# Decoder layer on one core: the expert routing's threshold search with experts on partitions

## The chip, the cores and the metric

The kernel runs on one core of a Trainium2 chip. The metric is the device time of one execution in microseconds (us); before the change its median over three runs is 3158.69 us (3157.57 to 3160.04). In what follows PE is TensorE, DVE is VectorE, ACT is ScalarE, POOL is GpSimd and SP is SyncE, whose queue issues most of the DMAs.

## What is computed

A decoder layer for 16 sequences of 256 tokens with 512 features: `x` goes through self-attention, cross-attention and a mixture of experts, each on a layer norm of `x` and each added to `x`. The change is in the mixture alone:

```python
flat_x = x.reshape(T, D)                                 # T = 4096 tokens, D = 512
shared_sum = _ffn(flat_x, shared_w1, shared_w2)          # every token
aff = sigmoid(flat_x @ gate_w + expert_bias)             # (4096, 7)
_, topk_idx = top_k(aff, 2)                              # each token chooses 2 of 7 experts
mask = (topk_idx[:, :, None] == arange(7)).any(axis=1)
score = where(mask, aff, -1.0).T
_, sel_idx = top_k(score, capacity)                      # each expert keeps its best 585 tokens
kept = take_along_axis(mask.T, sel_idx, axis=1)
w = where(kept, take_along_axis(aff.T, sel_idx, axis=1), 0.0)
out = vmap(_ffn)(flat_x[sel_idx], routed_w1, routed_w2)
routed_sum = zeros_like(flat_x).at[sel_idx].add(out * w[:, :, None])
return shared_sum + routed_sum
```

## The kernel before

The stages follow one another with a barrier between them: self-attention, cross-attention, `shared_and_route`, `routed_experts`. Each engine has its own instruction list, and semaphores order them (`wait_ge` waits, `then_inc` counts up). Every engine works through its list in order, so whatever stands behind a waiting instruction waits too.

`shared_and_route` has 4096 tokens as 32 tiles of 128 (`NT`), tokens on partitions. It runs in five parts.

- The norms (lines 1606 to 1767 on each engine): 8 groups of 4 tiles. DVE takes the moments and the reciprocal root of a group (`norm_of`, lines 1715 to 1728), ACT writes the normed rows and copies the transposed tiles out of PSUM (`gates`, line 1639), PE transposes the tiles and multiplies them with the gate weights (lines 1934 to 1948). The raw weights of the shared expert, `r1` and `r2`, lie in rows of `xn3` that belong to groups 6 and 7, so they are split into a high and a low part between groups 3 and 4: ACT writes the high parts (line 1661), DVE the low parts (line 1735), and ACT waits for these (line 1662) before it goes on with group 4. DVE's list has four groups, then the split, then four groups.
- The ranking (lines 1775 to 1790, DVE): for each token the experts that beat an expert are counted, an expert with rank under 2 is chosen, and the chosen affinities are the scores. All arrays are token tile by expert.
- The search (lines 1803 to 1826): the 585th best score of every expert is found as a 30-bit pattern, two bits a round, in 15 rounds. `try_bit` compares the 224 scores of each partition with three candidates (3 instructions) and sums the results by candidate and expert (1 reduce over 768); PE sums over partitions by a product with ones (`count_tokens`, line 1962), and `take_bit` forms the next candidates (5 instructions on 24 numbers). The rounds are woven into the first five of the 16 batches of the shared expert (`batch_of`), three in a batch: after the batch's start, after `hidden(now, 0)`, and before the last `norm_t`.
- The places (lines 1859 to 1905 on DVE, 2000 to 2009 on PE): tokens over the threshold and tokens equal to it are marked, prefix sums over all tokens give each kept token its slot, twice (`places`): first among the ties, then among the kept ones. A prefix sum is two products on PE (with a triangle and with ones), and five doubling steps on DVE. Then the slots of the first and the second expert of each token are taken apart. PE's batches go on behind its last wait, DVE's behind the whole.
- Eleven more batches of the shared expert, during which POOL issues 64 indirect DMAs that scatter the tokens to their slots in `xg` (line 1918). SP stores each batch and loads the first expert's rows once all are sent.

A batch on PE: products for gate and up of the first half (24 matmuls of 256 columns), a count if searching, four transposes for the next batch, the same 24 for the second half, a count, 12 matmuls of 512 columns with four transposes in between, and a count.

Of the kernel before, what the change touches and what calls it, by code (L numbers as in the profile page):

```python
# [6 lines left out]
F32 = mybir.dt.float32  # L7
# [8 lines left out]
P = 128  # L16
# [1484 lines left out]
def shared_and_route(nc, x2, gate_w, bias, w1, w2, low_tri, slot_base, token_ids, ident_in, xg, out, first, ident):  # L1501
# [8 lines left out]
    BITS, DIGIT, LINKS = 30, 2, 6  # L1510
# [5 lines left out]
    with ExitStack() as ctx:  # L1516
# [12 lines left out]
        def parts(name, shape):  # L1529
# [16 lines left out]
        W = [P, NT, EP]  # L1546
        spare = first.xin[:].rearrange("p t d -> p (t d)")
        rank, chosen, score, tied, kept, place, tot, cum, pick, tmp = (
            spare[:, n * NT * EP:(n + 1) * NT * EP].rearrange("p (t e) -> p t e", e=EP) for n in range(10))
        logits, aff = sb("logits", W), sb("aff", W)  # L1550
        over3 = sb("over3", [P, TRIED, NT, EP])
        beats, over = [over3[:, n, :, :] for n in range(2)], over3[:, 2, :, :]
        scan = [sb(f"scan{n}", W) for n in range(2)]
        by_expert = "p (e t) -> p e t"
        score_t = scan[0][:].rearrange("p t e -> p (t e)").rearrange(by_expert, e=EP)
        tried_t = over3[:].rearrange("p k t e -> p k (t e)").rearrange("p k (e t) -> p k e t", e=EP)
        base, ids = sb("base", [P, EP]), sb("ids", [P, NT, 1])
        cnt, need = sb("cnt", [P, EP]), sb("need", [P, EP])
        cnt3, passed = sb("cnt3", [P, TRIED, EP]), sb("passed", [P, TRIED, EP])
        bits, cand = (sb(n, [P, TRIED, EP], I32) for n in ("bits", "cand"))  # L1560
        thr, add = (sb(n, [P, EP], I32) for n in ("thr", "add"))
        ones, tri = sb("ones", [P, P]), sb("tri", [P, P])
        dest, has, at = (sb(n, [P, 2, NT]) for n in ("dest", "has", "at"))
# [7 lines left out]
        pre_ps, tot_ps = x_ps[:, 0:NT * EP], x_ps[:, NT * EP:2 * NT * EP]  # L1571
# [13 lines left out]
        counted, total_mm, sums_in, sums_mm = sem("counted"), sem("total_mm"), sem("sums_in"), sem("sums_mm")  # L1585
        sums_read, routed, sent = sem("sums_read"), sem("routed"), sem("sent")
        ids_in, aff_kept, stored = sem("ids_in"), sem("aff_kept"), sem("stored")
# [50 lines left out]
        def _(act):  # L1638
# [62 lines left out]
            act.activation(xn3[:, :, D:D + E], aff[:, :, 0:E], ACT.Copy)  # L1701
# [7 lines left out]
        def _(v):  # L1709
# [21 lines left out]
            with v.Fori(0, SPLIT_AT) as i:  # L1731
                norm_of(i)
# [3 lines left out]
            with v.Fori(SPLIT_AT, PAIRS) as i:  # L1736
                norm_of(i)
# [8 lines left out]
            def used(a):  # L1746
                return a[:, :, 0:E]

            def wide(a, n=NT):

                return a[:, 0:E].rearrange("p (o e) -> p o e", o=1).to_broadcast([P, n, E])

            for a in (rank, score, kept, tied, over3, cnt, cnt3):
                v.memset(a[:], 0.0)
            v.memset(ones[:], 1.0)
            v.memset(thr[:].bitcast(F32), 0.0)
            for k in range(TRIED):
                last = v.memset(bits[:, k, :], (k + 1) << (BITS - DIGIT))
            link(last)
            v.wait_ge(const_in, 48)  # L1760
            v.wait_ge(logit_mm, NT // G)
            v.tensor_tensor(logits[:], count_ps[:, 0:NT * EP].rearrange("p (t e) -> p t e", e=EP),
                            eb[:].rearrange("p (o e) -> p o e", o=1).to_broadcast(W), ALU.add).then_inc(logits_out, 1)
# [11 lines left out]
            for e in range(E):  # L1775
                one = aff[:, :, e:e + 1]
# [116 lines left out]
            for e in range(1, E):  # L1893
                link(v.tensor_tensor(cum[:, :, e:e + 1], cum[:, :, e - 1:e], kept[:, :, e:e + 1], ALU.add))
# [517 lines left out]
```

## Time and profile before

| | us |
|---|---|
| median of the runs | 3158.69 |
| the profiled execution | 3161.6 |
| its span, first to last instruction | 3159.8 |
| `shared_and_route`, inside the span | 2666.8 to 2972.7 |
| its norms | 2672.9 to 2747.3 |
| its ranking | 2753.7 to 2762.1 |
| five batches with the search | 2753.9 to 2830.9 |
| places | 2830.9 to 2855.0 |
| eleven batches without the search | 2844.8 to 2966.2 |
| `routed_experts` | 2972.7 to 3159.8 |

The stage is found by its lines, and each row above is the first or last start of the lines named in the section before. Busy shares over the whole span are PE 95%, DVE 68%, ACT 51%, POOL 22%; the stage has to be read by itself, since its parts have different limits. "PEclk" is the granted TensorE clock as a share of full speed.

### The profile page before, as it was taken

The page shows a single profiled execution, that of the slowest core. Times are in us where ns is not written, and L with a number is a line of the kernel's source. Part 1 is how long each engine was busy: PE and PEld are TensorE (multiplying, and loading weights), DVE is VectorE, ACT ScalarE, POOL GpSimd, SP SyncE. Part 2 cuts the span into 40 slices and gives each one's busy share as a digit, 9 for nine tenths or more (in the row PEclk, how much of TensorE's full clock was granted, in tenths as well). Part 3 has the DMA queues.
Part 4 walks back from the last instruction along what each step waited for, and adds up shares of the span by engine and source line. Part 5 has one row for each costly group of instructions (what it writes and reads, how often), then busy time and mean ns, then how long its engine had stood idle before and what let it go on. Part 6 is the DMA issues. An engine that isn't in the chain of part 4 may idle for free. (4 is left out here: it accounts for less than half of the span.)

```text
span 3159.8 us, 59872 instructions
## 1 busy us (share of the span) xinstructions
PE 2986.2 (95%) x19718; PEld 2654.9 (84%) x19718; DVE 2146.4 (68%) x6566; ACT 1615.6 (51%) x4368; POOL 698.9 (22%) x738
## 2 busy tenths in 40 slices
PE   5999999999999998799999999999999997779898
PEld 4898898989988897688888898888888886368797
DVE  5666666666666666687878778787877786584333
ACT  4444444444444444455555555555555554523354
POOL 1000000000000000333333333333333331006366
PEclk9999999999999999899999999999999998889999
DMA  3000200000000002000000000000000002503376
GB/s 137 21 20 20 73 20 20 20 20 20 25 35 20 20 20 100 24 27 27 27 27 23 17 27 27 27 18 21 27 27 27 27 27 95 192 34 122 116 177 148
DMA packets 87412, 149.67 MB, mean 47 GB/s; under 512 B 10526, under 2 KB 24350, under 8 KB 86864
## 3 DMA queue, kind: packets, MB, share of 16 engines
q1 hardware_dynamic: 77216, 132.31, 12.0%
q0 software_dynamic: 10160, 16.93, 2.5%
q8 instruction: 16, 0.26, 0.0%
q14 instruction: 20, 0.16, 0.0%
HBM read 97.81 MB, written 60.70 MB: 50 GB/s over the span
## 5 line engine op out<-in xcount | busy, mean ns | idle before, releaser
L1000 ACT ACTIVATE raw<-raw,b_top 128x256 f32<-128x256 f32 x518 | 259.4, 502 | 248.0 <-DVE b_top L1140 248.0
L555 POOL TENSOR_TENSOR a_res<-a_res,a_bp 128x512 f32<-128x512 f32 x32 | 41.0, 1282 | 1111.5 <-DVE a_pr L460 1111.5
L1283 POOL TENSOR_TENSOR b_qp_lo<-raw,b_qp_hi 128x256 fp32r<-128x256 f32 x130 | 95.2, 733 | 799.5 <-ACT raw L982 799.5
L1006 ACT ACTIVATE b_pt_hi<-b_t_ps 128x512 fp32r<-128x512 f32 x258 | 154.3, 598 | 208.1 <-PE b_t_ps L1403 208.1
L351 ACT ACTIVATE a_pr<-a_pr,a_top 128x128 f32<-128x128 f32 x259 | 104.1, 402 | 282.4 <-DVE a_top L450 282.4
L1140 DVE CUSTOM_DVE_ANT_0 raw<-b_s_ps,b_mask 128x256 f32<-128x256 f32 x518 | 198.4, 421 | 71.3 <-PE b_s_ps L1393 67.1
L104 PE MATMUL b_o_ps<-b_wvo_hi,b_z_hi 128*128 128x512 f32 x512 | 210.4, 411 | 1.6
L104 PE MATMUL a_o_ps<-a_wp_hi,a_y_hi 128*128 128x512 f32 x512 | 204.2, 399 | 0.0
L106 PE MATMUL a_o_ps<-a_wp_hi,a_y_lo 128*128 128x512 f32 x512 | 202.5, 396 | 0.0
L105 PE MATMUL a_o_ps<-a_wp_lo,a_y_hi 128*128 128x512 f32 x512 | 202.3, 395 | 0.0
L106 PE MATMUL b_o_ps<-b_wvo_hi,b_z_lo 128*128 128x512 f32 x512 | 201.9, 394 | 0.0
L105 PE MATMUL b_o_ps<-b_wvo_lo,b_z_hi 128*128 128x512 f32 x512 | 200.7, 392 | 0.0
L1155 DVE TENSOR_TENSOR b_pt_lo<-b_t_ps,b_pt_hi 128x512 fp32r<-128x512 f32 x258 | 177.3, 687 | 27.8 <-ACT b_pt_hi L1006 25.4
L1151 DVE TENSOR_TENSOR raw<-raw,b_rinv 128x512 f32<-128x512 f32 x259 | 182.7, 705 | 8.9
L104 PE MATMUL a_s_ps<-a_kt_hi,a_q_hi 128*128 128x128 f32 (+1 forms) x518 | 164.8, 318 | 0.5 <-DVE a_top L450 0.5
L1403 PE MATMUL b_t_ps<-b_ident,raw 128*128 128x128 f32 x1032 | 157.4, 275 | 6.5 <-DVE b_pt_lo L1155 2.7
L441 DVE SCALAR_TENSOR_TENSOR a_q_lo<-a_x_ps,a_bd,a_q_hi 128x256 fp32r<-128x256 f32 x130 | 62.9, 484 | 139.0 <-ACT a_q_hi L345 139.0
L104 PE MATMUL a_q_ps<-a_xt_hi,a_wd_hi 128*128 128x256 f32 x520 | 146.5, 282 | 10.0 <-issue 10.0
L345 ACT ACTIVATE a_q_hi<-a_x_ps,a_bd 128x256 fp32r<-128x256 f32 x130 | 61.6, 474 | 182.9 <-PE a_x_ps L106 182.9
L1403 PEld LDWEIGHTS b_t_ps<-b_ident,raw 128*128 128x128 f32 x1032 | 119.0, 140 | 40.3 <-issue 21.0
L457 DVE RECIPROCAL a_rinv<-a_rsum 128x2 f32<-128x2 f32 x259 | 42.8, 165 | 161.1 <-ACT a_pr L353 161.1
L104 PE MATMUL b_s_ps<-b_kt_hi,b_q_hi 128*128 128x256 f32 x518 | 148.6, 287 | 1.0 <-DVE b_top L1140 1.0
(373 smaller groups left out, 11088.8 us busy)
## 6 DMA issues: line engine op xcount, KB each, us to landing
e_xin<-xg SPq DMA_DIRECT2D x8, 1300.0 KB, 9.7
b_xin<-x SPq DMA_DIRECT2D x18, 512.0 KB, 4.0
b_ctr<-in_ctx_t SPq DMA_DIRECT2D x18, 512.0 KB, 4.7
xg<-s_zeros SPq DMA_DIRECT2D x7, 1300.0 KB, 16.3
a_xin<-in_x SPq DMA_DIRECT2D x17, 512.0 KB, 3.2
a_res<-in_x SPq DMA_DIRECT2D x16, 512.0 KB, 4.0
x<-a_res SPq DMA_DIRECT2D x16, 512.0 KB, 2.7
raw<-x SPq DMA_DIRECT2D x16, 512.0 KB, 3.6
```

Source lines behind the costliest of these rows:

```text
L104: pe.matmul(out, lhs[0], rhs[0], start=first, stop=False)
L105: pe.matmul(out, lhs[0], rhs[1], start=False, stop=False)
L106: return pe.matmul(out, lhs[1], rhs[0], start=False, stop=last)
L351: act.activation(pr[n][:, 0:P], pr[n][:, 0:P], ACT.Exp, bias=top[n][:, 0:1], scale=-1.0, accum_out=rsum[n][:, 0:1])
L441: v.scalar_tensor_tensor(q[h % 2][1][:], q_ps[h % 2][:, 0:S], bd[:, head:head + 1], q[h % 2][0][:].bitcast(F32), ALU.add, ALU.subtract).th ...
L1000: last = act.activation(pr[n][:, t, :], pr[n][:, t, :], ACT.Exp, bias=top[n][:, t:t + 1], scale=-1.0, accum_out=rsum[n][:, t:t + 1])
L1006: act.activation(pt[0][:, :, h % 2, :], t_ps[:].rearrange("p (k t) -> p k t", k=ST), ACT.Copy).then_inc(pt_hi, 1)
L1140: last = v.tensor_tensor_reduce(out=pr[n][:, t, :], in0=s_ps[:, t * S:(t + 1) * S], in1=mask[:, t, :], scale=-scale, scalar=3e38, op0=ALU.add,
L1151: v.tensor_tensor(pr[n][:], pr[n][:], inv, ALU.mult).then_inc(p_norm, 1)
L1155: v.tensor_tensor(pt[1][:, :, h % 2, :], t_ps[:].rearrange("p (k t) -> p k t", k=ST), pt[0][:, :, h % 2, :].bitcast(F32), ALU.subtract).th ...
L1283: g.tensor_tensor(qp[1][:], qplain[:], qp[0][:].bitcast(F32), ALU.subtract).then_inc(qp_lo, 1)
L1403: last = pe.transpose(t_ps[:, at:at + P], pr[n][:, t, k * P:(k + 1) * P], ident[:])
```

## The change

The arrays of the routing are laid out expert by token tile. The weight split moves behind group 5 on DVE; on ACT the high parts stay behind group 3, and the wait for the low parts moves behind group 5.

The ranking compares the experts at distance d in one instruction, six in all, and adds and subtracts the results into `net` in twelve chained steps. PE transposes the scores (two transposes ahead of its first batch, behind a wait for them), so that a partition holds the scores of one expert for 16 groups of tiles, and DVE copies the result to `flipped`. A round of the search is then three compares of 256 scores with one candidate per partition, each of which also writes its sum; the product that sums over partitions uses `same`, which joins the partitions of one expert, and `take_bit` has 3 numbers a partition instead of 24.

For the places, the threshold is transposed back on PE, ties and scores over it are marked in one array of 512, and one scan over the token tiles of each expert, with a restart at each, and two products of 512 columns into one PSUM bank give both prefix sums. The slots come from a minimum and a maximum over experts.

Instructions that only set constants are added ahead of the logits. DMAs are as before.

```diff
-            with v.Fori(0, SPLIT_AT) as i:
+            with v.Fori(0, PAIRS - 1) as i:
                 norm_of(i)
             for n, (raw, w) in enumerate(weights):          # DVE: the low parts
...
-            with v.Fori(SPLIT_AT, PAIRS) as i:
+            with v.Fori(PAIRS - 1, PAIRS) as i:
                 norm_of(i)
...
             for raw, w in weights:                          # ACT: the high parts
                 act.activation(w[0][:], raw, ACT.Copy).then_inc(w_hi, 1)
+            for g in range(2 * SPLIT_AT, NT // G - 2):
+                gates(g)
             act.wait_ge(w_lo, len(weights))
-            for g in range(2 * SPLIT_AT, NT // G):
+            for g in range(NT // G - 2, NT // G):
                 gates(g)
...
+            for d in range(1, E):
+                last = v.tensor_tensor(beats[d - 1], aff[:, 0:E - d, :], aff[:, d:E, :], ALU.is_ge)
+            link(last)
+            for d in range(1, E):
+                link(v.tensor_tensor(net[:, d:E, :], net[:, d:E, :], beats[d - 1], ALU.add))
+                link(v.tensor_tensor(net[:, 0:E - d, :], net[:, 0:E - d, :], beats[d - 1], ALU.subtract))
+            link(v.tensor_tensor(chosen[:, 0:E, :], net[:, 0:E, :], wide(limit[:, 0:E]), ALU.is_lt))
+            v.scalar_tensor_tensor(score_e[:, 0:E, :], aff[:, 0:E, :], LEAST_SCORE, chosen[:, 0:E, :], ALU.max,
+                                   ALU.mult).then_inc(scored, 1)
+            v.tensor_copy(cand[:], bits[:])
+            v.wait_ge(flip_mm, 1)
+            link(v.tensor_copy(flipped, flip_ps))
...
                 for n in range(TRIED):
-                    least = cand[:, n, 0:E].bitcast(F32).rearrange("p (e o) -> p e o", o=1).to_broadcast([P, E, NT])
-                    last = v.tensor_tensor(tried_t[:, n, 0:E, :], score_t[:, 0:E, :], least, ALU.is_ge)
-                last.then_inc(search, 1)
-                v.wait_ge(search, val(PER * LINKS, k * LINKS + 1 + SEED))
-                v.tensor_reduce(cnt3[:], tried_t, AX.X, ALU.add).then_inc(counted, 1)
+                    last = v.tensor_scalar(tried[:, n, :], flipped, cand[:, n:n + 1].bitcast(F32), None, ALU.is_ge,
+                                           ALU.add, accum_out=cnt3[:, n:n + 1])
+                last.then_inc(counted, 1)
...
+            v.tensor_scalar(thr_wide, thr[0:EP, :].bitcast(F32).to_broadcast([EP, P]), LEAST_KEPT, None,
+                            ALU.max).then_inc(thr_in, 1)
+            v.wait_ge(thr_mm, 1)
+            least = wide(thr_ps[:, 0:E])
+            v.tensor_tensor(over[:, 0:E, :], score_e[:, 0:E, :], least, ALU.is_gt)
+            v.tensor_tensor(tied[:, 0:E, :], score_e[:, 0:E, :], least, ALU.is_equal).then_inc(flags_in, 1)
+            v.wait_ge(flags_in, 1)
+            v.tensor_reduce(cnt[:, 0:E], over[:, 0:E, :], AX.X, ALU.add).then_inc(over_in, 1)
+            v.tensor_tensor_scan(cum, restart, flags, 0.0, ALU.mult, ALU.add).then_inc(cum_in, 1)
+            v.wait_ge(sums_mm, 1)
+            link(v.tensor_scalar(need[:, 0:E], over_ps[:, 0:E], -1.0, float(CAP), ALU.mult, ALU.add))
+            v.tensor_tensor(net[:, 0:E, :], before_tied[:, 0:E, :], wide(need[:, 0:E]), ALU.min)
+            link(v.tensor_tensor(chosen[:, 0:E, :], before_tied[:, 0:E, :], wide(need[:, 0:E]), ALU.is_lt))
+            v.tensor_tensor(net[:, 0:E, :], before_over[:, 0:E, :], net[:, 0:E, :], ALU.add).then_inc(sums_read, 1)
...
+            v.tensor_reduce(slot[:, 0, :], from_high[:, 0:E, :].rearrange("p e t -> p t e"), AX.X, ALU.min)
+            link(v.tensor_reduce(slot[:, 1, :], from_low[:, 0:E, :].rearrange("p e t -> p t e"), AX.X, ALU.max))
...
+            pe.wait_ge(scored, 1)
+            for k in range(2):
+                last = pe.transpose(flip_ps[:, k * P:(k + 1) * P],
+                                    score[:, k * P // EP:(k + 1) * P // EP, :].rearrange("p t e -> p (t e)"), ident[:])
+            last.then_inc(flip_mm, 1)
             with pe.Fori(0, SEARCHED) as i:
                 batch_of(i, True)
...
+            pe.wait_ge(thr_in, 1)
+            pe.transpose(thr_ps, thr_wide, ident[0:EP, 0:EP]).then_inc(thr_mm, 1)
+            pe.wait_ge(flags_in, 1)
+            pe.matmul(x_ps[:], tri[:], flags, start=True, stop=False)
+            pe.wait_ge(over_in, 1)
+            pe.matmul(over_ps, ones[:], cnt[:], start=True, stop=True)
+            pe.wait_ge(cum_in, 1)
+            pe.matmul(x_ps[:], ones[:], cum, start=False, stop=True).then_inc(sums_mm, 1)
+            pe.wait_ge(sums_read, 1)
             with pe.Fori(SEARCHED, B) as i:
                 batch_of(i, False)
```

## Rows read from the trace of the kernel before

**Rows 1.** Busy time by stretch: stretch, us, busy us of each engine, PEclk, DMA.
```profile
2775.73:2789.06 13.33, 10.89 (x74) 9.55 (x74) 11.88 (x36) 4.92 (x8) 0.00 (x0) 1.00 0.10 39
2828.90:2844.78 15.88, 4.55 (x11) 2.78 (x11) 10.36 (x36) 0.00 (x0) 0.00 (x0) 0.58 0.08 33
2844.78:2862.57 17.79, 13.83 (x69) 12.46 (x70) 12.19 (x39) 3.52 (x7) 5.12 (x5) 0.70 0.09 32
2862.57:2872.79 10.22, 10.07 (x70) 8.70 (x69) 4.33 (x9) 3.63 (x7) 7.78 (x8) 1.00 0.41 150
```

**Rows 2.** Timeline of the norms, ACT then DVE: start, us, engine, line, [idle before].
```profile
2704.76 2.88 ACT L1661 ACTIVATE s_w_hi<-s_xn 128x2048 fp32r<-128x2048 f32 x2
2716.07 2.93 ACT L1643 ACTIVATE s_xn<-s_acc,s_small 128x512 f32<-128x512 f32 x4 [8.44 <-DVE s_small L1727]
2729.63 2.93 ACT L1643 ACTIVATE s_xn<-s_acc,s_small 128x512 f32<-128x512 f32 x4
2735.97 2.93 ACT L1643 ACTIVATE s_xn<-s_acc,s_small 128x512 f32<-128x512 f32 x4
...
2706.73 3.43 DVE L1735 TENSOR_TENSOR s_w_lo<-s_xn,s_w_hi 128x2048 fp32r<-128x2048 f32 x2 [10.18 <-ACT s_w_hi L1661]
```

**Rows 3.** Timeline of the ranking and the first batch, DVE then PE.
```profile
2753.73 0.35 DVE L1782 TENSOR_TENSOR s_over<-s_aff 128x192 f32<-128x192 f32 x1
2762.08 1.00 DVE L1808 TENSOR_TENSOR s_over<-s_scan,s_cand 128x224 f32<-128x224 f32 x3 [0.22 <-DVE s_cand L1790]
...
2753.87 0.58 PE L104 MATMUL s_ps_gt<-s_xt_hi,s_w_hi 128*128 128x256 f32 x1 [1.41 <-DVE s_xt_lo L1767]
2764.12 0.62 PE L1964 MATMUL s_ps_count<-s_cnt,s_ones 128*128 128x24 f32 x2 [4.76 <-DVE s_cnt L1811]
2769.94 0.30 PE L104 MATMUL s_ps_up<-s_xt_hi,s_w_hi 128*128 128x256 f32 x1
```

**Rows 4.** Timeline of the second batch's three rounds, DVE then PE.
```profile
2778.02 0.99 DVE L1808 TENSOR_TENSOR s_over<-s_scan,s_cand 128x224 f32<-128x224 f32 x3 [0.34 <-DVE s_cand L1825]
2779.05 0.95 DVE L1811 TENSOR_REDUCE s_cnt<-s_over 128x24 f32<-128x768 f32 x1
...
2780.06 0.40 PE L1964 MATMUL s_ps_count<-s_cnt,s_ones 128*128 128x24 f32 x2 [1.19 <-DVE s_cnt L1811]
2783.68 0.40 PE L1964 MATMUL s_ps_count<-s_cnt,s_ones 128*128 128x24 f32 x2
2788.47 0.40 PE L1964 MATMUL s_ps_count<-s_cnt,s_ones 128*128 128x24 f32 x2 [1.05 <-DVE s_cnt L1811]
```

**Rows 5.** DVE's instructions by line and shape: count | busy us, mean ns | idle.
```profile
L460 DVE TENSOR_SCALAR a_pr<-a_pr,a_rinv 128x256 f32<-128x256 f32 x259 | 90.2, 348 | 0.0
L1140 DVE CUSTOM_DVE_ANT_0 raw<-b_s_ps,b_mask 128x256 f32<-128x256 f32 x518 | 198.4, 421 | 71.3 <-PE b_s_ps L1393 67.1
L1140 DVE DVE_READ_ACCUMULATOR2_ANT b_top<- 128x1 f32 x518 | 43.2, 83 | 0.0
L1862 DVE TENSOR_REDUCE s_cnt<-s_over 128x7 f32<-128x224 f32 x1 | 0.6, 553 | 0.0
L1789 DVE COPY s_scan<-e_xin 128x256 f32<-128x256 f32 x1 | 0.2, 250 | 0.0
L1894 DVE TENSOR_TENSOR e_xin<-e_xin 128x32 f32<-128x32 f32 x6 | 1.4, 229 | 0.2
```

**Rows 6.** Timeline of the places, their products and the scatter's end, by engine.
```profile
2830.94 0.39 DVE L1860 TENSOR_TENSOR s_over<-e_xin,s_thr 128x224 f32<-128x224 f32 x1
2854.81 0.20 DVE L1904 CAST s_slot_at<-s_at 128x64 uint32<-128x64 f32 x1
...
2683.89 5.64 PE L1945 MATMUL s_ps_y<-e_r,s_wg 128*8 128x512 f32 x8 [0.69 <-ACT e_r L1649]
2834.14 1.06 PE L2008 MATMUL s_ps_x<-e_xin,s_ones 128*128 128x256 f32 x2
...
2936.89 0.97 POOL L1918 DMA_INDIRECT xg<-s_xn,s_slot_at x1 [0.30 <-issue]
```

More of the change, by code:

```diff
@@ L1561, in shared_and_route, with in_spare, by_expert @@
-        thr, add = (sb(n, [P, EP], I32) for n in ("thr", "add"))
+        def in_spare(n, width=1):
+            return spare[:, n * NT * EP:(n + width) * NT * EP]
+        def by_expert(a):
+            return a.rearrange("p (e t) -> p e t", e=EP)
+        flags, cum, restart = in_spare(0, 2), in_spare(2, 2), in_spare(4, 2)
+        score, flipped = in_spare(6).rearrange("p (t e) -> p t e", e=EP), in_spare(7)
+        score_e = score.rearrange("p t e -> p e t")
+        net, chosen = by_expert(in_spare(8)), by_expert(in_spare(9))
@@ L1881, in _ @@
-            places(1, tied)
-            link(v.tensor_scalar(need[:, 0:E], count_ps[:, 0:E], -1.0, float(CAP), ALU.mult, ALU.add))
-            link(v.tensor_tensor(used(tmp), used(place), wide(need[:]), ALU.is_lt))
-            link(v.tensor_tensor(used(tmp), used(tmp), used(tied), ALU.mult))
-            link(v.tensor_tensor(used(kept), used(over), used(tmp), ALU.add))
-            v.sem_inc(sums_in, 1)
-            places(2, kept)
-            link(v.tensor_tensor(used(place), used(place), wide(base[:]), ALU.add))
@@ L1891, in _ @@
-            v.tensor_copy(cum[:, :, 0:1], kept[:, :, 0:1])
-            link(v.memset(cum[:, :, E:EP], 0.0))
-            for e in range(1, E):
-                link(v.tensor_tensor(cum[:, :, e:e + 1], cum[:, :, e - 1:e], kept[:, :, e:e + 1], ALU.add))
-            for s in range(2):
-                link(v.tensor_scalar(used(pick), used(cum), float(s + 1), None, ALU.is_equal))
-                link(v.tensor_tensor(used(pick), used(pick), used(kept), ALU.mult))
-                link(v.tensor_reduce(has[:, s, :], used(pick), AX.X, ALU.add))
-                link(v.tensor_tensor(used(tmp), used(pick), used(place), ALU.mult))
-                link(v.tensor_reduce(dest[:, s, :], used(tmp), AX.X, ALU.add))
@@ new lines, in _ @@
+            link(v.tensor_tensor(chosen[:, 0:E, :], before_tied[:, 0:E, :], wide(need[:, 0:E]), ALU.is_lt))
+            v.tensor_tensor(net[:, 0:E, :], before_over[:, 0:E, :], net[:, 0:E, :], ALU.add).then_inc(sums_read, 1)
+            link(v.tensor_tensor(chosen[:, 0:E, :], chosen[:, 0:E, :], tied[:, 0:E, :], ALU.mult))
+            v.tensor_tensor(net[:, 0:E, :], net[:, 0:E, :], wide(base[:, 0:E]), ALU.add)
+            link(v.tensor_tensor(chosen[:, 0:E, :], chosen[:, 0:E, :], over[:, 0:E, :], ALU.add))
@@ L1905, in _ @@
+            link(v.tensor_tensor(apart[:], slot[:, 1, :], slot[:, 0, :], ALU.subtract))
+            link(v.tensor_scalar(apart[:], apart[:], 2.0 * BIG, 4.0 * BIG, ALU.is_le, ALU.mult))
+            link(v.scalar_tensor_tensor(slot_at[:, 1, :], slot[:, 1, :], -BIG - 1.0, apart[:], ALU.add, ALU.add))
             v.sem_inc(routed, 1)
```

141 lines of the change are left out of this document (56 added, 85 removed).

## Prediction

> **What bounds the kernel now.** I first read the page's forty slices: PE is at nine tenths or more nearly everywhere, and the one stretch with holes is the mixture's, so the change can only pay there. Next the timeline of that stretch, engine by engine, to find its parts; then the busy times of each part, to see who ends it. A batch without the search lasts 10.22 us with PE busy 10.07 of them: PE bounds it. A batch with the search lasts 13.33 with PE busy 10.89 and DVE 11.88: neither is full, a chain between the two bounds it [rows 1]. In the timeline of such a batch PE idles 1.19 us before its first count and 1.05 before its third, each time for DVE, but not at all before the second [rows 4]. In the norms ACT idles 8.44 us for DVE, which idled 10.18 for ACT just before [rows 2]. In the places PE stands still except for short products: from 2828.90 to 2844.78, at a granted clock of 0.58, and the batch after it takes 17.79 us [rows 1], because DVE's list holds the routing until 2855.0 [rows 6]. So four things wait in turn, and each part of the change meets one of them.
>
> **1. The norms.** Before, DVE has done four groups at 2706.73 - 10.18 = 2696.55 and waits for the weights; ACT ends the high parts at 2704.76 + 2.88 = 2707.64 and waits until 2716.07. A group on DVE takes 2716.07 - (2706.73 + 3.43) = 5.9 us, a group on ACT and PE 2735.97 - 2729.63 = 6.34 at full clock [rows 2]. After, DVE goes straight on: group 4 is ready at 2702.5, group 5 at 2708.4, the low parts at 2711.8, groups 6 and 7 at 2717.7 and 2723.6. ACT wants them at 2707.64, 2713.98, 2720.32 and 2726.66: always later, by 2.6 us at the least. The last group thus starts at 2707.64 + 3 x 6.34 = 2726.66 instead of 2735.97: **9.3 us**, less only if a margin is used up (8.3). The memsets and constants added on DVE come after 2723.6, and the logits that DVE next waits for come 9.3 earlier than 2747.3, at 2738; that leaves over 14 us for some 20 short instructions, so they cost nothing.
>
> **2. Ranking and first batch.** From here I keep the old time axis. DVE starts at 2753.73 and reaches the first round at 2762.08, in 8.35 us [rows 3]. New: six compares without waits, about 1.2 us by the 0.35 of the widest; twelve chained steps between 0.35 (192 wide, [rows 3]) and 0.229 (32 wide, [rows 5]), each plus 0.04 for its link, some 3.9; two 224-wide ones, 0.85. Scores are there at 2759.65. Now a new wait: PE holds at `scored`, and its first 24 matmuls are queued behind that. They ran under the ranking before, from 2753.87 to 2764.12 - 4.76 = 2759.36, that is 5.49 us at half clock [rows 3]. After, two transposes (0.6, like the count's 0.62) delay them to 2760.3 and they end at 2765.8; the count comes at 2765.8 instead of 2764.12. DVE has the copy and the round done by 2762.4 and waits. The second 24 matmuls ended at 2770.4 and were at half clock nearly to the end: the first at full rate is at 2769.94, 5.8 us after PE took up work at 2764.12 [rows 3]. After, PE is busy without a break from 2760.3 and I take it that it gets full clock as late after that, near 2766; then the second 24 take 2780.06 - 1.19 - 2775.73 = 3.14 [rows 1, 4] and end at 2769.6, a gain of 0.8; at half clock they would end near 2772.2, a loss of 1.8. The third round's saving (below, 0.89) comes on top: **1.7 us** (-0.9 to 2.2).
>
> **3. Batches 2 to 5.** A round took from 2778.02 to PE's count at 2780.06, 2.04 us [rows 4]. New: three compares that also sum. No row shows a `tensor_scalar` that writes a sum. The nearest are the same shape with a scalar per partition and no sum, 348 ns, and another operation that sums, 421 ns and 83 ns for reading the sum [rows 5]. I take 0.35 each plus 0.10 to the count, 1.15, since three in a row overlap (three of 384 took 0.99 [rows 4]); bounds 0.87 (three of 0.25 plus the way) and 1.61 (three of 504 ns plus the way). The saving is 0.89 (0.43 to 1.17) and counts twice a batch: the second round already lies under PE's matmuls. The narrower `take_bit` I cost at nothing, five instructions that stay near their fixed time. A batch comes to 13.3 - 1.8 = 11.5, still above the 10.22 plus three short counts below which PE would take over. Four batches: **7.1 us** (3.4 to 9.3).
>
> One rule of the Trainium skill bears on this price: "VectorE: DVE Perf Modes", section "The perf-mode tier table", gives fp32 `tensor_scalar` from SBUF twice the rate of `tensor_tensor`. The trace agrees in the plain form (348 ns at 256 wide). Whether the form with a sum keeps it no row shows; if it does, the sum as a whole would be about 2.5 us lower.
>
> **4. To PE's restart.** Counted from 2828.90, where the sixth batch would have started [rows 1]: adds and the last `take_bit` until 2830.94 [rows 6], 2.0 us as before. Then threshold and transpose 0.75, two marks 0.8: 3.6. PE: a product of 512 columns costs 1.41 at half clock with 8 columns of weights (5.64 for four) and 1.06 at 256 columns with 128 [rows 6]; I take 1.75 (1.41 to 2.12), twice, and 0.5 for the small one: 7.7. The scan and the reduce lie under the first product and the small one (2.2 us together); the scan has no row, and I bound it by one pass and two passes of a 512-wide instruction, 0.7 and 1.4, so with 0.5 ahead of it it stays covered; at full clock, with products near 1.0, it could be late by 0.5. Then four DVE instructions, 1.4, and 0.2 to PE: 9.4 instead of 15.88. **6.5 us** (5.0 to 8.5; the upper end has PE at full clock).
>
> Strided views are the other open price: the new code writes the scores, and reads them for both marks, every 32 bytes. The reduce over such a view took 553 ns for 224 elements, the copy of 256 only 250 [rows 5], so the rows differ; 0.16 apiece lies inside the bounds. "Advanced Engine Details and Errata", section "SBUF Cachelines", of the Trainium skill says that accesses which each touch another 16-byte line pay; the reduce agrees, the copy does not, and four such instructions on the path would make the sum 0.6 us smaller.
>
> **5. The sixth batch.** PE takes 24 matmuls, then waits for DVE, which was busy until 2855.0: 17.79 us instead of 10.22 [rows 1, 6]. After, DVE has some eleven short instructions behind PE's restart, 3.5 us, free at 12.8; PE's first 24 end between 12.5 and 14.9. No wait of note remains, only half the difference of 5.49 and 3.14 for the slow clock: 11.4. **6.4 us** (4.5 to 7.5). The scatter is released as much earlier as the batches; its last issue, at 2936.89 [rows 6], lies 29 us ahead of the stage's last batch, and POOL and SP have nothing else moved past them. No DMA is added.
>
> **Sum.** 9.3 + 1.7 + 7.1 + 6.5 + 6.4 = 31.0 us, off the profiled execution's 3161.6 (span 3159.8): 3130.6. That execution is 2.9 above the median of the runs, so against 3158.7 the forecast is 3127.7, rounded to **3128**. All terms at their low ends give 20.3, or 3138; all at their high ends 36.8, or 3122.
>
> **Rivals.**
> *A, the summing compare is dear.* If a compare costs as much as compare and reduce did, 0.65, a round is no shorter: terms 3 and 0.9 of term 2 go, 23 us remain, **3136**. For it: a sum costs a second instruction [rows 5]. Against: 504 ns is the dearest such pair in the trace.
> *B, PE stays at full clock and the compare is cheap.* Term 4 and 5 gain 3, the rounds 2.5: **3122**. For it: PE waits less long in the places. Against: it had fallen after the last such wait [rows 1].
> *C, the norms' gain is eaten,* by a stall for data or for the small buffers, though not for DVE's time: 22 us remain, **3137**. Against: the margins under 1.
> *D, slower: the clock.* PE now waits from the first transposes to `scored`, then counts thrice a batch with small gaps. If the clock stays at 1.2 GHz through the search, PE's 10.07 us a batch go toward 20, some 8 more than the 11.5 forecast. From the fourth such batch the 31 us are spent; all five batches give 3128 + 40 = **3168**. For it: 0.58 and 0.70 after the waits [rows 1]. Against: today's search batches hold 1.00 with more idle time, and the new ones have less.
> *E, no gain,* two of the five terms given back by something not seen and DVE's waits longer: within 6 us of now.
>
> **How the numbers follow.** Forecast 0.60, A 0.13, B 0.12, C 0.08, D 0.04, E 0.03. The range 3120 to 3139 holds the forecast, A, B and C with their bounds and leaves D and E out. A measurement of this kernel can tell about 0.2%, 6 us, from no change. Faster: 0.93 (forecast, A, B, C); same 0.03; slower 0.04.
>
> **What would show it.** In the norms no idle time of ACT for DVE near 8 us and the last group some 9 us earlier; the first gate matmul behind the score transposes; a search batch near 11.5 us with waits of a few tenths before the first and third count; the summing compare near 350 ns; 9 to 10 us without batch matmuls in the places; a sixth batch near 11.4 without a wait for DVE. Batches of 13 us would make A right, a clock of 0.5 inside them D, ACT idle in the norms C.

## The result, and the profile after

The changed kernel takes 3128.36 us (3127.02 to 3129.24) against 3159.09 us (3157.57 to 3160.04) for the kernel before on the same chip: a ratio of 0.9903, 95% interval 0.9886 to 0.9920, 30.7 us faster. Its profiled execution takes 3128.93 us, with a span of 3127.1; before, these were 3161.6 and 3159.8.

Busy time of the changed kernel by stretch, in the columns of [rows 1]: the second batch with the search, the places up to PE's restart, the sixth batch, the seventh.

```profile
2759.76:2771.45 11.69, 10.79 (x75) 9.42 (x75) 9.66 (x42) 4.92 (x8) 0.00 (x0) 1.00 0.12 45
2806.44:2815.82 9.38, 4.48 (x7) 1.78 (x8) 6.03 (x17) 0.00 (x0) 0.00 (x0) 0.61 0.15 57
2815.82:2827.28 11.46, 11.33 (x69) 9.99 (x69) 6.09 (x17) 3.64 (x7) 5.49 (x6) 0.87 0.14 54
2827.28:2837.50 10.22, 10.10 (x69) 8.69 (x69) 4.28 (x8) 3.63 (x7) 7.78 (x9) 1.00 0.41 150
```

Line by line against [rows 1]: 13.33 has become 11.69, 15.88 has become 9.38, 17.79 has become 11.46, and a batch without search or places is 10.22 in both. PE's busy time in a search batch is nearly the same (10.89, 10.79), so it is PE's waits that have shrunk.

The norms on ACT, to be held against [rows 2]: start, us, line, idle before in brackets.

```profile
2702.56 2.88 ACT L1677 ACTIVATE s_w_hi<-s_xn 128x2048 fp32r<-128x2048 f32 x2
2705.31 2.93 ACT L1659 ACTIVATE s_xn<-s_acc,s_small 128x512 f32<-128x512 f32 x4
2710.51 2.91 ACT L1659 ACTIVATE s_xn<-s_acc,s_small 128x512 f32<-128x512 f32 x4
2716.81 2.93 ACT L1659 ACTIVATE s_xn<-s_acc,s_small 128x512 f32<-128x512 f32 x4
```

The 8.44 us for DVE are gone: the group behind the split starts when the split ends. The groups behind it are shorter too. The same two groups in the kernel before and then in the changed one, in the columns of [rows 1]:

```profile
2716.07:2729.63 13.56, 12.08 (x48) 6.66 (x48) 11.70 (x47) 10.75 (x19) 0.00 (x0) 0.65 0.73 261
2705.31:2716.81 11.50, 9.72 (x51) 4.77 (x49) 10.76 (x32) 10.63 (x20) 0.00 (x0) 1.00 1.06 381
```

Behind the wait of before the granted clock was 0.65; without the wait it is 1.00.

The first search batch: DVE's last step of the scores, PE's score transposes, the first and last of its first 24 matmuls around the clock's return, the first two counts.

```profile
2746.26 0.56 DVE L1813 SCALAR_TENSOR_TENSOR e_xin<-s_aff,e_xin 128x224 f32<-128x224 f32 x1
2746.88 0.69 PE L2000 MATMUL s_ps_count<-e_ident,e_xin 128*128 128x128 f32 x2 [7.25 <-DVE e_xin L1813]
2747.22 0.56 PE L104 MATMUL s_ps_gt<-s_xt_hi,s_w_hi 128*128 128x256 f32 x1
2750.14 0.41 PE L105 MATMUL s_ps_up<-s_xt_lo,s_w_hi 128*128 128x256 f32 x1
2750.36 0.36 PE L106 MATMUL s_ps_up<-s_xt_hi,s_w_lo 128*128 128x256 f32 x1
2750.55 0.29 PE L104 MATMUL s_ps_up<-s_xt_hi,s_w_hi 128*128 128x256 f32 x1
2751.63 0.28 PE L1967 MATMUL s_ps_count<-s_cnt,s_same 128*128 128x3 f32 x2
...
2755.12 0.28 PE L1967 MATMUL s_ps_count<-s_cnt,s_same 128*128 128x3 f32 x2
```

PE stands for 7.25 us at the scores. Matmuls then come every 0.21 us until 2750.4 and every 0.12 after: the granted clock goes from 1.2 to 2.4 GHz at 2750.5, 3.6 us after PE took up work at 2746.88.

The first round of the third batch, three summing compares, and that batch's three counts ([rows 4] before).

```profile
2773.55 0.48 DVE L1834 TENSOR_SCALAR_CACHE_REDUCE s_wins<-e_xin,s_cand 128x256 f32<-128x256 f32 x1 [0.25 <-DVE s_cand L1849]
2773.96 0.08 DVE L1834 DVE_READ_ACCUMULATOR s_wins<-e_xin,s_cand 128x1 f32 x1
2773.96 0.48 DVE L1834 TENSOR_SCALAR_CACHE_REDUCE s_wins<-e_xin,s_cand 128x256 f32<-128x256 f32 x1
2774.36 0.48 DVE L1834 TENSOR_SCALAR_CACHE_REDUCE s_wins<-e_xin,s_cand 128x256 f32<-128x256 f32 x1
2774.90 0.39 PE L1967 MATMUL s_ps_count<-s_cnt,s_same 128*128 128x3 f32 x2 [0.32 <-DVE s_wins L1834]
2778.49 0.28 PE L1967 MATMUL s_ps_count<-s_cnt,s_same 128*128 128x3 f32 x2
2782.53 0.39 PE L1967 MATMUL s_ps_count<-s_cnt,s_same 128*128 128x3 f32 x2 [0.35 <-DVE s_wins L1834]
```

The compares follow each other every 0.40 us. PE waits 0.32 before the first count (1.19 before) and not at all before the second; before the third it waits 0.35 (1.05 before).

The places, DVE and PE: adds, threshold, marks, scan, products, restart.

```profile
2808.39 0.21 DVE L1882 TENSOR_SCALAR s_wins<-s_thr 8x128 f32<-8x128 f32 x1
2808.66 0.27 PE L2007 MATMUL s_ps_count<-e_ident,s_wins 8*128 8x8 f32 x1 [2.38 <-DVE s_wins L1882]
2808.96 0.55 DVE L1886 TENSOR_TENSOR e_xin<-e_xin,s_ps_count 128x224 f32<-128x224 f32 x1 [0.36 <-PE s_ps_count L2007]
2809.43 0.54 DVE L1887 TENSOR_TENSOR e_xin<-e_xin,s_ps_count 128x224 f32<-128x224 f32 x1
2810.03 2.08 PE L2009 MATMUL s_ps_x<-e_xin,s_tri 128*128 128x512 f32 x2 [1.10 <-DVE e_xin L1887]
2810.32 1.22 DVE L1890 TENSOR_TENSOR_SCAN e_xin<-e_xin 128x512 f32<-128x512 f32 x1
2812.19 2.05 PE L2013 MATMUL s_ps_x<-e_xin,s_ones 128*128 128x512 f32 x2
2814.28 0.17 DVE L1893 TENSOR_SCALAR s_need<-s_ps_count 128x7 f32<-128x7 f32 x1 [2.75 <-PE s_ps_x L2013]
2815.82 0.58 PE L104 MATMUL s_ps_gt<-s_xt_hi,s_w_hi 128*128 128x256 f32 x1 [1.58 <-DVE e_xin L1896]
```

The scan ends at 2811.54, before PE is through with its first product and the small one: it is covered. The two products of 512 columns are not; with the marks they are the path.

### The profile page after: what moved, and what is told of

Read it like the earlier page. It is cut to its first block and busy times, and to the rows that moved or that the text cites. A ratio compares the mean times of both kernels' runs of the same rounds, so it can differ in the third digit from the quotient of the medians.

```text
span 3127.1 us, 59809 instructions
## 1 busy us (share of the span) xinstructions
PE 2976.5 (95%) x19717; PEld 2646.0 (85%) x19717; DVE 2125.3 (68%) x6557; ACT 1615.2 (52%) x4368; POOL 698.9 (22%) x738
```

## The experiments

The stage's parts in every kernel, each from the trace of its profiled execution, in us. "Norms": the stage's first DMA issue to the last group's start on ACT; "first batch": from there to the second search batch; "batch": one search batch; "places and sixth": from the sixth batch's earliest start (the end of the fifth) to the seventh's start; "stage": first DMA issue to the expert stage's first matmul. The last column is the median; e9 ran once, e8 and e10 twice. The medians come from several chips: the kernel before took 3159.06 us beside e1 to e4, 3158.70 beside e5 to e8, 3161.0 beside e9 and e10.

| kernel | norms | first batch | batch | places and sixth | stage | median |
|---|---|---|---|---|---|---|
| before | 69.15 | 39.76 | 13.3 | 33.7 | 305.93 | 3159.09 |
| after | 58.43 | 36.61 | 11.68 | 20.84 | 273.59 | 3128.36 |
| e1, norms alone | 58.68 | 39.97 | 13.19 | 33.9 | 295.32 | 3150.14 |
| e2, norms undone | 69.26 | 36.55 | 11.79 | 21.93 | 285.86 | 3141.58 |
| e3, extra compare, rounds 1 and 3 | 57.79 | 36.75 | 12.46 | 19.92 | 274.94 | 3131.28 |
| e4, extra compare, round 2 | 58.43 | 36.67 | 11.67 | 20.75 | 273.50 | 3127.71 |
| e5, flips later | 57.14 | 35.94 | 11.69 | 21.88 | 272.36 | 3128.75 |
| e6, half of the sixth early | 58.64 | 36.73 | 11.69 | 16.60 | 269.38 | 3123.95 |
| e7, e5 and e6 | 56.40 | 36.84 | 11.69 | 16.58 | 267.19 | 3122.56 |
| e8, dense scores | 58.05 | 38.09 | 11.68 | 18.87 | 272.36 | 3125.89 |
| e9, plain extra compares | 56.25 | 36.87 | 11.67 | 20.82 | 271.58 | 3125.91 |
| e10, after again | 58.47 | 36.63 | 11.69 | 20.78 | 273.66 | 3129.55 |

With the new order of the norms their column still runs from 56.25 to 58.68 though nothing in them was edited. It goes with the granted clock of the stage's first 56 us: 0.81 where the norms take 58.4 us or more, 0.85 and 0.86 in e7 and e9. So a difference of 2 us in a stage or a median need not be the edit's. The kernels before and after had the same clock, 0.65, in the first 30 us, ahead of the split.

### The norms alone, and all but the norms

e1 is the kernel before with the new order of the norms; e2 is the changed kernel with the old order:

```diff
 # e1, DVE and ACT; e2 is the reverse, on the changed kernel
-            with v.Fori(0, SPLIT_AT) as i:
+            with v.Fori(0, PAIRS - 1) as i:
...
-            act.wait_ge(w_lo, len(weights))
-            for g in range(2 * SPLIT_AT, NT // G):
+            for g in range(2 * SPLIT_AT, NT // G - 2):
+                gates(g)
+            act.wait_ge(w_lo, len(weights))
+            for g in range(NT // G - 2, NT // G):
```

> The kernel before with the new order of the norms alone: DVE does the groups of tokens up to the last pair ahead of the weights' split, ACT takes those groups before the low parts; ranking, search and places are left as they were. Theory (the norms are a step of their own, and what they save is kept to the end): the last group starts 10.7 us earlier against the stage's first DMA issue than in the kernel before, 9.3 from the wait for DVE that goes and 1.3 from a group after the split whose product PE finished meanwhile; ranking, the five search batches (13.3 us each), places and sixth batch (17.8 us) last as before; the time falls by 10.7 us, a ratio of 0.9966 to before. Rival 1: the small part is something else in the changed routing, and here the norms give 9.3, ratio 0.9971. Rival 2: the gain is given back later, at a DMA or at the expert stage, and the time falls by less than 6 us.

> The changed kernel with the norms' order of before: all that the change does to ranking, search and places stays. Theory (the parts add): the idle time of ACT for DVE near 8.4 us returns, the stage starts its ranking 10.7 us later than in the changed kernel, search batches stay at 11.7 us and the sixth batch at 11.5; the time is 20 to 22.5 us below before (ratio 0.9930 to 0.9937), near 3138. Rival: the constants and memsets that the change adds on DVE were hidden only by the earlier norms, and without that they come onto the path: a gain of 17 to 19 us (ratio 0.9943). For the clock: if the early return of 2.4 GHz in the first search batch (3.5 us after PE resumed) belongs to the new ranking, it returns here after 3.5 us too; if it depends on how long PE had worked before in the norms, after about 5.8 us as in the kernel before.

e1: 0.9971 (0.9960 to 0.9983), 8.9 us; in its trace the last group is 10.5 us earlier, and the expert stage 10.6. The time alone can't tell 10.7 from 9.3; the trace says 10.5 and that it is kept to the stage's end. e2: 0.9941 (0.9927 to 0.9954), 17.5 us; by the trace the expert stage starts 20.1 us earlier than before. The 17.5 by itself would fit the rival; the trace decides, below. The wait is back, and the pace behind it is the old one:

```profile
2715.92 2.93 ACT L1659 ACTIVATE s_xn<-s_acc,s_small 128x512 f32<-128x512 f32 x4 [8.43 <-DVE s_small L1743]
2721.58 2.93 ACT L1659 ACTIVATE s_xn<-s_acc,s_small 128x512 f32<-128x512 f32 x4 [0.35 <-DVE s_small L1743]
2727.04 0.59 ACT L1670 ACTIVATE s_xs<-s_ps_y 8x512 f32<-8x512 f32 x1 [2.54 <-PE s_ps_y L1946]
2729.56 2.93 ACT L1659 ACTIVATE s_xn<-s_acc,s_small 128x512 f32<-128x512 f32 x4
```

The parts nearly add: 10.6 + 20.1 = 30.7 us of stage against 32.3 for both. The 1.6 that are missing stand in the table: the search batches of e2 are 0.1 longer than the changed kernel's (why stays open; e1's are 0.1 shorter than those before, so the order of the norms goes with it), and its places and sixth batch take 1.1 more, since the clock returns 5.9 us after PE's restart there instead of 3.0. The constants that the change adds on DVE cost nothing without the new norms either: e2's norms are 69.26 against 69.15 before, its first batch 36.55 against 36.61. In e2 the clock returned 3.5 us after the score transposes, as in the changed kernel. That does not tie the early return to the new ranking: in e1, with the old one, the clock is back 3.0 us after PE's first gate matmul, in the kernel before 5.8 us after it.

### What a count costs, and where

```diff
                 v.wait_ge(search, val(PER * LINKS, k * LINKS + SEED))
+                if k in (0, 2):            # e4: (1,)
+                    v.tensor_scalar(more[:], flipped, cand[:, 0:1].bitcast(F32), None, ALU.is_ge, ALU.add,
+                                    accum_out=more_cnt[:])
                 for n in range(TRIED):
```

> The changed kernel with one more summing compare (the first candidate, into a tile that nobody reads) ahead of the three in the first and the third round of each search batch. Theory (these two rounds are on the path, PE waits a few tenths of a us for each): each extra compare costs its spacing, 0.40 us, so a search batch goes from 11.68 to 12.48 us; over five batches 4.0 us, less what the first one hides; near 3132, read from the trace's batches. Rival (PE or the DVE's whole load sets the batch, and the waits are only where the slack shows): a batch grows by less than 0.2 us. Rival 2 (the price of a count is latency of reading the sum, paid once a round): the round grows by less than 0.2 us though its compares are four.

> The changed kernel with one more summing compare (the first candidate, into a tile that nobody reads) in the second round of each search batch alone. Theory (that round lies under PE's matmuls with about 1 us to spare): the second count still makes no wait, a search batch stays at 11.68 us within 0.1, and the time is that of the changed kernel. Rival (DVE's total load bounds the batch): a batch grows by 0.4 us, 2 us in all, half of what the extra compare in two rounds costs.

The first count of e3's third batch, to be held against the 0.32 above:

```profile
2776.39 0.38 PE L1971 MATMUL s_ps_count<-s_cnt,s_same 128*128 128x3 f32 x2 [0.70 <-DVE s_wins L1838]
```

In e3 the batch is 0.78 us longer, 0.39 for each of the two compares, and PE's waits for the first and third count are 0.70 and 0.73 instead of 0.32 and 0.35; in e4 the batch does not change. So rounds one and three are the path and round two is free, as the prediction had it, and a compare on the path costs its spacing, not its 0.475 + 0.083 us. Both rivals fall. The whole grew less than 4 us (3131.28, 2.9 over the changed kernel; the stage 1.4): e3's norms are 0.6 shorter, its first batch, where the clock returned earlier, grew by only 0.1, and its sixth batch ran at 2.4 GHz from its start:

```profile
2819.62:2829.83 10.21, 10.09 (x68) 8.69 (x68) 6.13 (x17) 3.63 (x7) 4.51 (x5) 1.00 0.13 50
```

That is 10.21 us at a granted clock of 1.00, against 11.46 at 0.87.

Then the price itself: in round two two more compares, without sums, over the same scores and over the strided view.

```diff
+                if k == 1:
+                    v.tensor_scalar(more[:], flipped, cand[:, 0:1].bitcast(F32), None, ALU.is_ge)
+                    v.tensor_scalar(by_expert(more2[:]), score_e, cand[:, 0:1].bitcast(F32), None, ALU.is_ge)
```

> The changed kernel with two compares more in the second round of each search batch, where the round lies under PE's matmuls and an extra compare cost no time: one of the same operands as the search's, without the sum, and one that reads the strided scores (224 of them) without the sum; nobody reads what they write. It measures prices. Theory (the sum takes the compare out of the quick form): the plain compare over 256 takes about 0.35 us as the row of before has it and the summing one 0.475; the strided one takes about 0.16 more than a dense one of its width, near 0.48. Rival (the price is the operands' or the place's in this loop, not the sum's): the plain compare takes 0.475 too.

DVE's instructions of e9 from the first search batch to the places, by line: count, busy us, mean ns.

```profile
L1838 DVE TENSOR_SCALAR_CACHE_REDUCE s_wins<-e_xin,s_cand 128x256 f32<-128x256 f32 x45 | 19.2, 475 | 1.4 <-DVE s_cand L1853 0.9 <-DVE e_xin L1818 0.3
L1838 DVE DVE_READ_ACCUMULATOR s_wins<-e_xin,s_cand 128x1 f32 x45 | 3.7, 82 | 0.0
L1836 DVE TENSOR_SCALAR s_more<-e_xin,s_cand 128x256 f32<-128x256 f32 x5 | 2.3, 463 | 0.0
L1835 DVE TENSOR_SCALAR s_more<-e_xin,s_cand 128x256 f32<-128x256 f32 x5 | 1.7, 346 | 0.0
```

The plain compare takes 346 ns, in the same loop and over the same operands as the summing one at 475. So the sum costs 129 ns and a read of 82. What counts on the path is the spacing: in these rows the next instruction starts 0.26 us after a plain compare and 0.40 after a summing one. The Trainium skill, "VectorE: DVE Perf Modes", section "The perf-mode tier table", gives fp32 `tensor_scalar` from SBUF twice the rate of `tensor_tensor`. By the time per added element the plain form agrees: in the kernel before `tensor_scalar` goes from 195 ns at 64 elements to 278 at 224, 0.52 ns each, and in the changed kernel `tensor_tensor` from 191 at 32 to 359 at 192, 1.05 each. The summing form, at 475 ns, is slower even than a `tensor_tensor` of 256 (424 ns), so it does not keep that rate, and the 2.5 us that the prediction named for that case did not come. Reading the strided scores takes 463 ns, 117 more than dense (both over 256 elements, not the 224 of the expectation).

### The stride of the scores

```diff
-            v.scalar_tensor_tensor(score_e[:, 0:E, :], aff[:, 0:E, :], LEAST_SCORE, chosen[:, 0:E, :], ALU.max,
+            link(v.scalar_tensor_tensor(logits[:, 0:E, :], aff[:, 0:E, :], LEAST_SCORE, chosen[:, 0:E, :], ALU.max,
...
+            v.tensor_copy(score_e[:, 0:E, :], logits[:, 0:E, :]).then_inc(scored, 1)
...
-            v.tensor_tensor(over[:, 0:E, :], score_e[:, 0:E, :], least, ALU.is_gt)
+            v.tensor_tensor(over[:, 0:E, :], logits[:, 0:E, :], least, ALU.is_gt)
```

> The changed kernel with the scores written densely, copied once into the strided view that the transposes read, and read densely by both marks of the places. Theory (each operand that steps 32 bytes from element to element makes the operation dearer): the marks fall from 0.55 to 0.39 us each, the combining instruction from 0.56 to 0.39 us, and a copy of about 0.25 us or, if a strided write costs as a strided read does, 0.4 us comes on; the time of the whole stays within 0.3 us. Rival (the marks are dear for their second operand, the broadcast threshold read from PSUM, not for the stride): the marks stay at 0.55 us.

DVE's instructions of e8, by line: the copy, the combining step, the two marks.

```profile
L1815 DVE COPY e_xin<-s_logits 128x224 f32<-128x224 f32 x1 | 0.6, 554 | 0.0
L1813 DVE SCALAR_TENSOR_TENSOR s_logits<-s_aff,e_xin 128x224 f32<-128x224 f32 x1 | 0.4, 391 | 0.0
L1887 DVE TENSOR_TENSOR e_xin<-s_logits,s_ps_count 128x224 f32<-128x224 f32 x1 | 0.4, 389 | 0.3 <-PE s_ps_count L2008 0.3
L1888 DVE TENSOR_TENSOR e_xin<-s_logits,s_ps_count 128x224 f32<-128x224 f32 x1 | 0.4, 379 | 0.0
```

Dense, the marks fall from 0.55 to 0.38 and the combining step from 0.56 to 0.39, with the PSUM operand unchanged: the stride is the price, 0.16 to 0.17 us for 224 elements, and the rival falls. A copy that writes the strided view takes 554 ns, more than either figure of the expectation, where the copy of [rows 5], which reads one and writes densely, took 250 for 256. The Trainium skill says in "Advanced Engine Details and Errata", section "SBUF Cachelines", that accesses which each touch another 16-byte line pay: marks, combining step, e9's compare and this copy agree, the reading copy of [rows 5] alone does not. As an edit it gains the two marks and loses the copy. What else differs in e8's columns is the clock: it returned 6.0 us after the transposes, so the first batch is 1.5 longer (0.4 of that is the copy), and at the places it returned before PE's restart, so the sixth batch is 10.2.

### Two moves on PE

e5 puts the score transposes behind the first batch's first 24 matmuls; e6 puts the sixth batch's first 24 matmuls ahead of the place products; e7 does both.

```diff
 # e5
...
-            pe.wait_ge(scored, 1)
-            for k in range(2):
-                last = pe.transpose(flip_ps[...])
-            last.then_inc(flip_mm, 1)
-            with pe.Fori(0, SEARCHED) as i:
+            with pe.Fori(0, 1) as i:
+                batch_of(i, True, flips)       # flips() behind the first 24
+            with pe.Fori(1, SEARCHED) as i:
                 batch_of(i, True)
...
 # e6: threshold() behind 12 matmuls, sums() (the products) behind 24
...
-            with pe.Fori(SEARCHED, B) as i:
+            with pe.Fori(SEARCHED, SEARCHED + 1) as i:
+                batch_of(i, False, sums, threshold)
+            with pe.Fori(SEARCHED + 1, B) as i:
                 batch_of(i, False)
```

> The changed kernel with the two score transposes moved on PE from ahead of the first search batch to behind its first 24 matmuls, so that those run under the ranking again as in the kernel before. In the changed kernel these 24 start at 2747.22 us, the second 24 start at 2752.16. Theory (the wait at the scores costs PE the time of its first 24 matmuls, less the search round that they hide): the second 24 now start when the first count is in, near 2749.7, 2.4 us earlier; at full clock this stays a gain of about 2 us up to the second batch, first batch 12.5 us from the scores on less 2. Rival (the clock takes it back): PE works through the 24 at 1.2 GHz, then has a hole of some 2 us until the count, and the clock falls again or has not come back, as in the kernel before, where the second 24 took 5.5 us instead of 3.1; then the second 24 end where they do now and the gain is 0 (from -1 to 0.5). Both are to be read from the first batch and the granted clock; 2 us are under what the times can tell.

PE in e5: the first gate matmul, the transposes, the first two counts.

```profile
2743.11 0.58 PE L104 MATMUL s_ps_gt<-s_xt_hi,s_w_hi 128*128 128x256 f32 x1 [1.41 <-DVE s_xt_lo L1794]
2748.96 0.44 PE L2003 MATMUL s_ps_count<-e_ident,e_xin 128*128 128x128 f32 x2 [0.62 <-DVE e_xin L1813]
2751.45 0.59 PE L1967 MATMUL s_ps_count<-s_cnt,s_same 128*128 128x3 f32 x2 [2.06 <-DVE s_wins L1834]
2756.51 0.28 PE L1967 MATMUL s_ps_count<-s_cnt,s_same 128*128 128x3 f32 x2
```

The rival holds, nearly: the first batch is 0.7 us shorter than the changed kernel's in e5 and 0.2 longer in e7, where the theory had 2 shorter and the rival 0.5 at most. From the transposes to the second count it takes 7.55 us instead of 8.24, and in e7 8.47. The second 24 matmuls do start 1.6 us sooner behind the transposes (3.7 instead of 5.3 us), but PE has stood 2.06 us at the first count, the clock falls again at 2751.29 and comes back at 2754.70, and they take 3.9 (in e7 4.8) instead of 3.0. The time is 3128.75, 0.9903 (0.9886 to 0.9919): nothing that can be told from the changed kernel.

> The changed kernel with the first 24 matmuls of the sixth batch moved ahead of the place products on PE (12 of them ahead of the threshold's transpose, 12 behind it), into the time in which PE waits for the last search step. Theory (PE is idle there and those matmuls come after the places only by the order of its list): from the sixth batch's planned start (2806.44 in the changed kernel) to the seventh's start it took 9.38 + 11.46 = 20.8 us; now 24 matmuls go out of that chain, 4.4 us at the clock they had, the products are quicker at a higher clock by up to 1.5, and the threshold's transpose and the products start up to 1 us later; DVE's list behind the restart may hold the second half by up to 1.6. A gain of 3.5 to 5.5 us, near 3124. Rival (DVE's list sets the end): threshold, marks, scan, places and the hidden products of the sixth batch follow each other on DVE, whatever PE does between: a gain of less than 1 us. Of the clock: if the fall to 1.2 GHz at the places comes from PE's idle time there, it is shorter or absent now, and the sixth batch's rest runs at 2.4 GHz.

Stretch from the sixth batch's start to the seventh's in the changed kernel, and in e6; then the places of e6.

```profile
2806.44:2827.28 20.84, 15.81 (x76) 11.78 (x76) 12.12 (x33) 3.64 (x7) 5.49 (x6) 0.75 0.14 55
```

```profile
2808.39:2824.99 16.60, 12.62 (x76) 9.91 (x76) 12.15 (x33) 3.52 (x7) 3.32 (x4) 1.00 0.13 50
...
2812.25 1.02 PE L2016 MATMUL s_ps_x<-e_xin,s_tri 128*128 128x512 f32 x2
2813.57 1.13 PE L2020 MATMUL s_ps_x<-e_xin,s_ones 128*128 128x512 f32 x2 [0.18 <-DVE e_xin L1890]
2816.10 0.66 PE L1961 MATMUL s_ps_x<-e_ident,s_xs 128*128 128x128 f32 x4 [1.40 <-DVE e_xin L1896]
2821.51 0.47 PE L104 MATMUL s_ps_y<-s_w_hi,s_gt_hi 128*128 128x512 f32 x1 [1.89 <-DVE s_gt_lo L1827]
```

The same instructions in 16.60 instead of 20.84 us. PE's clock does not fall at all (1.00 against 0.75); the products take 1.02 and 1.13 instead of 2.08 and 2.05. Now the scan is late, by 0.18 us, where the prediction had named half a us for full clock, and what is left of PE's waiting (1.40 and 1.89) is for DVE's list: that part of the rival is true, but the gain in this stretch is 4.2 us, as the theory had it (3.5 to 5.5), not under 1. 3123.95 us, 0.9888 (0.9872 to 0.9905).

> The changed kernel with both moves on PE: the score transposes behind the first batch's first 24 matmuls, and the sixth batch's first 24 matmuls ahead of the place products. Theory (the two are apart and add): the sum of what the two give alone, 5.5 to 7.5 us under the changed kernel, near 3122. Rival: the first move gives nothing because of the clock, and this is the second alone, 3.5 to 5.5 us.

e7: 3122.56 us, 0.9889 (0.9873 to 0.9906). It is the second move alone: places and sixth batch 16.58, first batch 36.84. Its and e6's medians are 4 to 6 us under the changed kernel's, but the intervals overlap and the chips differ; that e6 is the better kernel rests on the 4.2 us in the trace. The stage of e7 is another 2.2 us shorter for its norms, in which nothing was edited (see the clock behind the table).

### The changed kernel once more

> The changed kernel itself once more, for its clock: the norms, the first search batch and the sixth batch by the trace. Theory (the clock comes back 3 to 4 us after PE's restart because of what this program does): first batch 12.5 us and sixth batch 11.5 us again, each within 0.2. Rival (the clock's changes fall differently against the program from execution to execution): the first batch anywhere from 12.5 to 13.6 us, the sixth from 10.2 to 12.6, which the other kernels have shown, with the same instructions.

3129.55 us, 0.9902 (0.9873 to 0.9930). Norms, first batch, batch, places and sixth batch agree with the first trace within 0.1 us, and the clock returns 3.7 us after the transposes (3.6). So two executions agree with the theory, but they do not exclude the rival: over the kernels above the delay is 3.0 (e3), 3.5 (e2), 3.8 (e4), 3.9 (e6), 4.3 (e9) and 6.0 (e8) with the same instructions on PE and an idle time of 7.2 to 7.7 us ahead of them. In all eight traces the clock had fallen before that idle time began, 9.4 to 11.0 us ahead of the restart. In seven of them it stayed at 1.2 GHz for the same 13.7 us, in e8 for 17.1. So among the seven the delay differs because the fall came sooner or later against the program; what sets that moment no run here shows.

## Why the prediction was right, point by point

The forecast was 3128 and the median 3128.36; part of that closeness is luck. Inside the stage the five terms give 33.2 us in the profiled executions, not 31.0; 0.8 are lost again before the expert stage and 1.8 in it, and 2.1 are gained ahead of the stage, in code that is the same. That makes 32.7 from span to span. The medians differ by 30.7, since the profiled execution of before lay 2.5 us over its median and the changed kernel's 0.6. The expert stage took 187.05 us before and 186.7 to 188.8 in the kernels since, the changed one at the upper end; what decides that was not settled.

- **Norms: 9.3 predicted, 10.7 measured** (12.8 from span to span, less the 2.1). Mechanism and order were right; what was off is the length of a group. The sum took three groups at 6.34 behind the split. The first took 5.20, as it does not wait for PE's logits product, which PE finished during the split; that wait is 0.9 us in a usual group. The 6.34 was the distance of the last two groups in [rows 2], and the first behind the split is another case. e1 and e2 give 10.5 and 10.8. By the rows 8.6 us are the wait and 2.1 the two groups behind it, which ran at a lower clock before (13.56 and 11.50 us above); the sum had both, as it went by the last group's start.
- **Ranking and first batch: 1.7 predicted (-0.9 to 2.2), 3.15 measured,** outside its bounds. The failed step is "I take it that it gets full clock as late after that": 5.8 us, from one event of [rows 3], was taken for a constant. It came after 3.6 us, so the first 24 matmuls took 4.4 us instead of 5.5, and the second count came 1.7 earlier than the sum had it. The kernels with the new ranking show delays from 3.0 to 6.0 us for the same work on PE, so the term could not be had closer than about 1 us: e8's first batch, with 6.0, is 1.1 us longer beyond its copy. The ranking itself (7.4 us to the first round) and the wait at the scores came as predicted. What e5 adds: that wait costs next to nothing here, since working before it only moves PE's hole behind the matmuls, and the clock falls there.
- **Batches 2 to 5: 7.1 predicted, 6.5 measured.** The mechanism was right (e3, e4); mis-sized was the compare, 0.40 apart instead of 0.35, a round of 1.34 instead of 1.15. The 0.35 was the length of a plain compare taken for a spacing; by e9 a plain one is 0.26 apart, and the sum adds 0.14. It lies between the bounds, far from rival A's 0.65 each. By itself it would leave 5.6 us, two rounds of 0.70 less in four batches. The other 0.9 were put at nothing: mainly the narrower `take_bit`, which behind the third count takes 1.06 us to the next round instead of 1.23.
- **To PE's restart: 6.5 predicted, 6.5 measured.** Marks done after 3.53 us (3.6), restart after 9.38 (9.4). Inside, the two marks took 1.0 instead of 0.8 and the threshold 0.57 instead of 0.75, which cancel; the scan took 1.22 of the bounded 0.7 to 1.4 and was covered; the products came every 1.87 us (1.75); the stride cost 0.16 for each mark, as the bounds allowed.
- **Sixth batch: 6.4 predicted, 6.3 measured,** 11.46 us without a wait for DVE. The clock's share is real: 10.2 where it is back by the restart (e3, e8), 12.5 and 12.6 where it takes 5.7 and 5.9 us (e5, e2).
- **The rivals.** A would have left batches of 13 us: none. B had the clock at full speed in the places: it was 0.61; in e6, where PE has work there, it is 1.00. C: no new wait in the norms. D: the granted clock in the search batches is 1.00. E: 30.7 us.

## What to carry to other kernels

Where an engine stands in a short chain between two others, look first for work that is already released and stands behind the wait only by the order of the list: half a batch ahead of the place products was worth 4.2 us, in part because the clock also stayed up. Before moving work the other way, see where the hole goes: in e5 it moved by a few us and cost the same. A price that is worked out from the nearest row should be asked for its form (a sum, a stride): here each made an instruction dearer by a third or more. And a chain pays for the spacing of its instructions, not for their length.

## What the runs showed of the hardware that was not expected

- The clock's return after a pause of PE took 3.0 to 6.0 us from the restart, and at the places it came from 1.8 us before PE's restart (e8) to 5.9 behind it (e2). This moves the sixth batch between 10.2 and 12.6 us and is as large as an edit of 1 or 2 us: of e3's 4 us on the path 1.2 were given back in that batch.
- A summing `tensor_scalar` of 256 elements takes 475 + 82 ns, 129 ns over the plain form, but three in a row come every 0.40 us: each starts before the one ahead has ended in the rows. The instruction behind a plain one starts after 0.26 us (e9).
- A copy that writes every 32 bytes takes 554 ns for 224 elements, one that reads every 32 bytes 250 for 256 [rows 5].
